# Graph layer with scatter and segment sums: a group's two sums moved inside VectorE's step

### Which function is being tuned?

```python
h = x @ W_in
Wij = ssp(f_ij[:, 0, :] @ W_f1 + b_f1) @ W_f2 + b_f2      # one filter row per edge
x_ij = h[idx_j] * Wij * f_ij_cutoff                       # one message per edge
agg = jax.ops.segment_sum(x_ij, idx_i, num_segments=n_atoms)
out = ssp(agg @ W_o1 + b_o1) @ W_o2 + b_o2
return _layernorm(x + out, axis=-1)                       # ssp(v) = softplus(v) - log 2
```

### Which lines change?

Within VectorE's step the order of calls is changed. Nothing else is.

```diff
             def edge_step(i, c):
+                rank_step(i, c + 1, 0)
+                hot_step(i, c + 1, 0)
                 sum_step(i, c - 1, 0)
-                rank_step(i, c + 1, 0)
+                rank_step(i, c + 1, 1)
+                sum_step(i, c - 1, 1)
                 pick_step(i, c + 2)
-                sum_step(i, c - 1, 1)
-                rank_step(i, c + 1, 1)
-                hot_step(i, c + 1, 0)
                 msg_step(i, c)
                 rank_step(i, c + 1, 2)
                 hot_step(i, c + 1, 1)
```

### Where does the old version spend its time?

The page is one execution under the profiler, slowest core; times in us unless marked ns, Lnnn a source line. Parts: engine busy times, 40 slices in busy tenths (PEclk is TensorE's granted clock), DMA queues, the critical chain, the costliest instruction groups (busy, mean ns, idle before and its releaser), DMA issues.

```text
span 3044.3 us, 76032 instructions
## 1 busy us (share of the span) xinstructions
PE 2160.8 (71%) x15872; PEld 1742.7 (57%) x16068; DVE 2357.5 (77%) x8639; ACT 1445.1 (47%) x3604; POOL 1704.5 (56%) x1720
## 2 busy tenths in 40 slices
PE   5666666566765777677777777777777777778886
PEld 4544444445544565555556566655665665677775
DVE  6687777777776877777777788888888888777776
ACT  1456666666666444444444444545444444300344
POOL 3277777777777655555555556766666666600000
PEclk9788888988888999999999999999999999999998
DMA  5533333333332655555555555555555555477764
GB/s 166 181 94 97 98 96 99 95 95 100 97 97 89 181 144 147 145 142 158 141 147 146 145 154 157 167 162 158 160 161 159 157 159 161 137 209 212 196 187 133
DMA packets 237956, 436.01 MB, mean 143 GB/s; under 512 B 48843, under 2 KB 76435, under 8 KB 237667
## 3 DMA queue, kind: packets, MB, share of 16 engines
q1 hardware_dynamic: 179776, 309.51, 38.4%
q0 software_dynamic: 56256, 120.64, 11.0%
q10 hardware_dynamic: 1739, 4.09, 0.4%
HBM read 303.95 MB, written 130.09 MB: 143 GB/s over the span
## 4 chain that ended last, share of the span: by engine, by line
issue 31%; DVE 29%; POOL 13%; DVEq 12%; DMA 5%; PE 5%; SPq 3%; ACT 1%; POOLq 0%; ACTq 0%
POOL slots L485 13%; DVE rank_all L1019 8%; DVEq L1051 7%; DVE arena L996 6%; DVE next_slot L1022 4%; DMA slots<-arena,row_idx 3%; PE ps L666 2%; DVE arena L1040 2%; DVE agg_t L1057 2%; DVE arena L1008 2%; SPq L399 1%; SPq L407 1%; DVE pick_bits L987 1%; DMA arena<-slots 1%; DVEq L1057 1%
## 5 line engine op out<-in xcount | busy, mean ns | idle before, releaser
L485 POOL DMA_INDIRECT slots<-arena,row_idx x1664 | 1661.5, 998 | 938.7 <-DVE arena L1008 507.5
L666 PE MATMUL ps<-arena 128*128 128x128 f32 x5728 | 817.2, 291 | 222.4 <-DVE agg_t L1057 222.1
L666 PEld LDWEIGHTS ps<-arena 128*128 128x128 f32 x5728 | 723.0, 200 | 291.8 <-issue 146.7
L797 ACT ACTIVATE arena<-ps,cut_sb 128x128 f32<-128x128 f32 x1664 | 475.6, 368 | 683.3 <-PE ps L641 673.0
L653 PE MATMUL ps<-w_f_sb,arena 128*128 128x128 f32 x3328 | 467.7, 286 | 254.3 <-DVE arena L996 252.7
L651 PEld LDWEIGHTS ps<-bias,ones 128*128 128x128 bf16 x416 | 40.5, 97 | 891.7 <-DVE arena L996 766.2
L1019 DVE SCALAR_TENSOR_TENSOR rank_all<-ramp_sb,hi_f,next_slot 128x104 f32<-128x104 f32 x1664 | 534.4, 321 | 17.1 <-DVE row_idx L1031 11.6
L1022 DVE SCALAR_TENSOR_TENSOR next_slot<-ramp_sb,hi_f,next_slot 128x104 f32<-128x104 f32 x1664 | 541.0, 325 | 0.2
L1040 DVE SCALAR_TENSOR_TENSOR arena<-arena,block_low,ramp_sb 128x512 f32<-128x512 f32 x716 | 525.1, 746 | 18.7 <-DMA arena<-slots 18.0
L1057 DVE TENSOR_TENSOR agg_t<-agg_t,ps 128x128 f32 x716 | 205.6, 287 | 396.1 <-issue 308.2
L653 PEld LDWEIGHTS ps<-w_f_sb,arena 128*128 128x128 f32 x3328 | 468.0, 203 | 22.7 <-issue 9.8
(11 more groups left out here) (109 smaller groups left out, 1115.4 us busy)
## 6 DMA issues: line engine op xcount, KB each, us to landing
arena<-slots SPq DMA_DIRECT2D x716, 264.0 KB
dst_rep_bits<-dst SPq DMA_DIRECT2D x208, 256.0 KB
slots<-arena,row_idx POOLq DMA_INDIRECT x1664
h_win<-h_parts SPq DMA_DIRECT2D x208, 96.0 KB, 2.1
rbf_in<-rbf_t SPq DMA_DIRECT2D x208, 84.0 KB
h_parts<-agg_t SPq DMA_DIRECT2D x25, 384.0 KB, 3.2
x_in<-x_cols SPq DMA_DIRECT2D x25, 256.0 KB, 3.8
x_in<-x_rows SPq DMA_DIRECT2D x25, 256.0 KB, 3.6
```

What stands on the lines that cost most here:

```text
L485: nc.gpsimd.indirect_dma_start(out=slots, out_offset=bass.IndirectOffsetOnAxis(ap=row_idx[:, c % RING, q:q + 1].bitcast(u32), axis=0), in_ ...
L666: last = nc.tensor.matmul(ps_c[:, turn(c, r, 2), 0:P], chunk[:, turn(c, r, CHUNK_BUFS), t, 0:FEAT], one_hot[:, turn(c, r, ONE_HOTS), t, :] ...
L797: last = nc.scalar.activation(h_cut[:, c % 2, q, :], ps_h[:, c % 2, q * FEAT:(q + 1) * FEAT], ACT.Copy, scale=cut_sb[:, ds(group(i, c) * T ...
```

### How long did it take before?

| | us |
|---|---|
| median of 3 runs | 3046.58 (3046.08 to 3050.85) |
| profiled execution, its own time | 3046.2 |
| span of that execution | 3044.3 |
| VectorE (DVE) busy | 2357.5 (77%) |
| TensorE (PE) busy | 2160.8 (71%) |
| GpSimd (POOL) busy | 1704.5 (56%) |
| ScalarE (ACT) busy | 1445.1 (47%) |

### What was expected?

VectorE was taken to set the pace between about 1000 and 2660 us, with register reads exposed ahead of the sums. Savings of 228 x 0.4 + 24 x 0.45 = 102 us gave 2945 us, range 2870 to 3015.

### Did it help?

The edit saved 2.5% of the run time.

| | before | after |
|---|---|---|
| median, us | 3046.33 (4 runs, 3042.36 to 3050.85) | 2971.33 (4 runs, 2968.23 to 2972.51) |
| ratio, with its 95% interval | | 0.9752 (0.9735 to 0.9769) |
| profiled execution, its own time | 3046.2 | 2970.6 |
| span | 3044.3 | 2968.8 |
| VectorE busy | 2357.5 (77%) | 2389.8 (80%) |

The kernel is 75 us faster.

A forecast was written before the change was run, and what follows sets the result against it.

The forecast's parts named there:

- The direction: Whole kernel: faster, with chance 0.85; within 0.2% 0.06, slower 0.09.
- 102 us: Steps with ranks and sums: 228 loop steps x 0.4 us plus 24 straight-line steps x 0.45 us saved.
- this gap is the sum's read of a column: Ahead of the first sum in straight-line code: 0.70 us after the cast, 0.54 idle, for its register read.
- The prediction put the first read under a rank and a one-hot: Behind the cast: first read covered by rank and 0.75 us one-hot; second only by sum and rank, partly waiting.
- both waits from one step: Loop step shown: both sums wait, 0.62 and 0.57 us, with register arithmetic added to the reads.
- 293.2 us of idle time: VectorE ahead of the sums, about 1000 to 2660 us: 400 waits put down to issue, not another engine.
- 24 straight-line steps: Steps with ranks and sums outside the loops, of some 252 in all: 0.45 us saved in each.
- In the tail without ranks the cyclic order of sums and one-hots hardly changes.: Tail, steps without ranks: order of sums and one-hots stays nearly the same; no size given.
- TensorE stayed off VectorE's path in the loops: Chunk products start about 1 us later; TensorE idles more than that ahead of the filter product, so stays off path.
- The way to slower: Loops: sequencer limits, reads stay exposed, later sums delay TensorE; 0.2 us more per step, about 3092 us; slower 0.09.

### Why was the prediction right, and where it missed?

The forecast was 2945 us, in a range from 2870 to 3015, from 3046.58; measured were 2971.33. The direction and the cause held. 102 us were to be saved, and 75 were: 97.6 in the stages with ranks and sums, less 15.2 that the tail lost, and less 7.0 in the first stage, which has no sums; four kernels that have the order of before there took 976 to 988 us in it, so the 7.0 can't be put down to the change.

**The main cause: register reads on VectorE, exposed ahead of the sums, now run under other work.** In the second loop with sums (108 steps) the idle time ahead of a step's first sum fell from 0.76 us to nothing. The prediction said that this gap is the sum's read of a column, which the sequencer reaches only when the cast that ends the step before has got past its wait for the fourth rank. That is shown: with the sums left in their old places and only the first read put ahead of the cast, the kernel took 2859.41 us (0.937 of before) and the first sum's gap fell to nothing; with no reads at all, in the old order and with every sum into the same 128 columns, it took 2691.47 us (0.8815) and no sum had a gap but the first at the head of a loop's turn. A wait for TensorE's products, which the old profile named as releaser of some of these gaps, would have stayed in both. The chain of the kernel before has pieces of VectorE's sequencer on the read's line (start us, us, what), between the start of the cast at 1906.08 and the sum at 1906.78:

```profile
1906.17 0.08 DVEq L1051
...
1906.32 0.19 DVEq L1051
```

The first is the end of the load of the column, the second the register arithmetic on it. The load itself starts at 1905.98, 0.05 us after the fourth rank has written the result that the cast waits for. The same 0.05 us stands in all 11 straight-line steps, and from the start of the load to the start of the sum some 0.80 us go by. Only the end of the rank and the cast run over it, and 0.54 us stay idle.

The Trainium skill, in "Perfetto Trace Analysis", section "Sequencer Loop", has an engine instruction pushed into a queue where it waits for its semaphores, while control instructions start executing in microcode. By that alone the load could have started as soon as the cast was pushed; in the trace it starts only when the cast's wait is met. In the run with the read moved ahead of the cast it starts 1.45 us before the fourth rank's result in straight-line code, so here it was held.

**What the read runs under decides how much is saved.** The prediction put the first read under a rank and a one-hot, and held that part of the second one's wait would stay, with only a sum and a rank over it. In the second loop the mean gaps went from 0.76 to 0.00 us for the first sum and from 0.28 to 0.42 for the second: the second wait did not only stay, it grew. With the second sum behind a pick alone instead of a rank, its gap was 0.48 us there, and the kernel took 2989.16 us.

**The size in these stages was near.** Estimated were 0.4 us a loop step and 0.45 a straight-line step; measured 0.39 (47.1 us in 120 steps), 0.38 (6.490 to 6.113 us in the other loop) and 0.59 (6.5 us in 11). Together with the steps beside them these stages gave 97.6 us for the 102 that were summed up. In part that is luck. The estimate took both waits from one step, 0.62 and 0.57 us; the means in the second loop were 0.76 and 0.28, and the second grew where it was to shrink. Of the 293.2 us of idle time that the prediction put down to reads, 85 stood at the heads of 19 turns of the first loop, and the change got little of them: 72 are still there, ahead of a rank. And the forecast counted 24 straight-line steps with ranks and sums where the trace has 17. In the second loop VectorE's idle time of every size went from 1.07 to 0.59 us a step, but its busy time from 5.42 to 5.51, so the step became shorter by only 0.38: the instructions overlap less in the new order. A sum starts 0.71 us after the start of the one-hot ahead of it, where the message product started 0.66 us after it, and the rank starts 0.22 us after the cast, where a sum without a read had started 0.07 us after it.

**The step that failed: "In the tail without ranks the cyclic order of sums and one-hots hardly changes."** The cycle is the same, but the one-hot ahead of the first sum is now that of a later chunk, whose load may not have landed. A tail step with two sums went from 2.56 to 2.89 us and the tail from 394.5 to 409.7 us. With the old order put back in the tail alone, it took 394.8 us and the kernel 2961.42. One-hots that wait for a load (22 times instead of 4) go with it; the full path of the 15 us was not isolated.

TensorE stayed off VectorE's path in the loops, as forecast: its chunk products wait for the later sums, yet VectorE's waits for the filter product are 0.4 us in all in the first loop and none of over 0.15 us in the second. Little is left, though: TensorE's idle time ahead of the filter product went from 1.09 to 0.12 us a step in the first loop and from 1.25 to 0.20 in the second. The way to slower, reads that stay exposed one rank apart and hold up TensorE, was half seen: the second read stays exposed by 0.4 us, but it was exposed by 0.28 before.

### What carries over to other kernels?

A gap that the profile puts down to "issue" ahead of an instruction with a register in its address is worth a look at what the sequencer must get past before the register's read: put the read ahead of that wait (here 186 us in the spans), or work that needs no read between the wait and the read (here 75 us). The first gave more here, and it leaves the order of the sums and one-hots alone. When an order is changed for one stage, go through every other stage that runs the same code: here the tail, which had nothing to gain, lost 15 us.

### What was not expected of the hardware?

In the first loop with sums VectorE stood still at the heads of 19 of the 20 turns: for 4.48 us in the mean in the old order, 3.78 in the new one and 3.40 with the read ahead of the cast; in the second loop, which has the same six steps, only about 0.5 us. Without the reads, 0.40 us was left in the first loop too. So some 3 us at each of 19 heads go away with the reads, though they are not the time of one read. What goes away with them is the loading of instructions. These rows are of the DMA queue for instructions during the first loop (packets, MB, share), first of the kernel before, 1030 to 1876 us, and then of the one without reads, 1036 to 1680 us; the programs differ on VectorE alone:

```profile
q14 instruction: 99, 0.81, 0.3%
```

```profile
q14 instruction: 4, 0.03, 0.0%
```

The changed kernel has 99 there too, and in the second loop the kernel before has 7 and the one without reads 6. That VectorE stands still until such a load lands is likely, but no run isolates it. The Trainium skill, in "Advanced Engine Details and Errata", section "ISA Cache", has an engine's instruction cache hold two lines of 256 instructions. The traces show 311 instructions of VectorE in a turn of the kernel before and 251 in one without reads. By the page's figure, as an estimate, 251 in a row lie in at most two lines and 311 in two or three, by where they start; that would fit a stall in one loop and not in its twin, and no run here shows it.

A read of one register by VectorE left 0.57 us idle ahead of the sum in straight-line code and 0.76 in the second loop, where more register arithmetic goes with each step: more than the sum itself (0.29 us). These are the exposed parts: the load takes 0.30 us in the median, and from its start to the start of the sum 0.81 us go by, in straight-line code and in both loops alike.
